# A transformer layer on one core: the fourth tile of V in the second slot instead of the first

**Profile.** The page is one execution under the profiler, slowest core; times in us unless marked ns, Lnnn a source line. Parts: engine busy times, 40 slices in busy tenths (PEclk is TensorE's granted clock), DMA queues, the critical chain, the costliest instruction groups (busy, mean ns, idle before and its releaser), DMA issues.

```text
span 1039.8 us, 15273 instructions
## 1 busy us (share of the span) xinstructions
PE 1028.0 (99%) x4966; PEld 871.7 (84%) x4966; DVE 794.1 (76%) x2153; ACT 510.6 (49%) x1170; POOL 475.6 (46%) x370
## 2 busy tenths in 40 slices
PE   8999999999999999999999999999999999999997
PEld 7888888888888888888888888888888878888885
DVE  6776767787888888888888999876466697478776
ACT  6465555655556556555555455552422441342443
POOL 5254224333443433433524645441379675658632
PEclk9999999999999999999999999999999999999999
DMA  8887676767666656666565455511021012011013
GB/s 263 283 267 228 205 227 201 213 200 210 200 203 175 189 186 193 198 197 183 160 196 162 148 160 163 160 50 41 1 82 41 0 41 69 13 36 46 11 41 121
DMA packets 95807, 149.89 MB, mean 144 GB/s; under 512 B 9201, under 2 KB 60401, under 8 KB 95729
## 3 DMA queue, kind: packets, MB, share of 16 engines
q1 hardware_dynamic: 88816, 136.35, 42.8%
q10 hardware_dynamic: 6912, 12.59, 4.2%
HBM read 94.37 MB, written 54.53 MB: 143 GB/s over the span
## 4 chain that ended last, share of the span: by engine, by line
PE 91%; DVE 3%; POOL 2%; issue 1%; DMA 1%; SPq 1%; ACT 0%; POOLq 0%; ACTq 0%; DVEq 0%
PE ps L1595 67%; PE ps L1629 11%; PE ps L1835 10%; SPq L498 1%; PE ps L1754 1%; PE ps L1651 1%; POOL raw L698 1%; POOL work L806 1%; DMA raw<-in_w_q 1%; DVE work L1453 1%; POOL work L800 0%; DMA fraw<-in_w_gate 0%; DVE mid_lo L1149 0%; PE ps L1756 0%; DVE raw L1477 0%
## 5 line engine op out<-in xcount | busy, mean ns | idle before, releaser
L674 POOL TENSOR_TENSOR pt_lo<-pt_lo,pt_hi 128x512 fp32r<-128x512 f32 (+1 forms) x128 | 200.0, 1585 | 269.4 <-ACT pt_hi L936 268.0
L1042 ACT ACTIVATE probs<-probs,negmax 128x128 f32<-128x128 f32 (+3 forms) x256 | 141.9, 556 | 178.3 <-DVE negmax L1326 178.3
L1595 PE MATMUL ps<-xt_hi,wa_lo 128*128 128x512 f32 x348 | 136.2, 391 | 0.0
L1595 PE MATMUL ps<-xt_lo,wa_hi 128*128 128x512 f32 x348 | 136.0, 391 | 0.0
L1595 PE MATMUL ps<-xt_hi,wa_hi 128*128 128x512 f32 x348 | 135.8, 390 | 0.0
L1299 DVE STREAM_TRANSPOSE turned<-probs 128x256 f32<-128x256 f32 (+1 forms) x384 | 133.7, 379 | 2.2
L1321 DVE CUSTOM_DVE_ANT_0 probs<-ps,mask 128x256 f32<-128x256 f32 (+2 forms) x192 | 103.4, 552 | 2.1 <-issue 0.5
L1595 PE MATMUL ps<-wd_hi,mid_hi 128*128 128x512 f32 x256 | 100.7, 393 | 0.0
L698 POOL TENSOR_SCALAR raw<-fraw,nthr 128x512 f32<-128x512 f32 x48 | 83.7, 1749 | 35.5 <-DVE wa_hi L1224 14.3
L1595 PE MATMUL ps<-wd_hi,mid_lo 128*128 128x512 f32 x256 | 99.7, 389 | 0.0
L1595 PE MATMUL ps<-wd_lo,mid_hi 128*128 128x512 f32 x256 | 99.6, 389 | 0.0
(11 more groups left out here) (248 smaller groups left out, 2372.3 us busy)
## 6 DMA issues: line engine op xcount, KB each, us to landing
aside<-turned SPq DMA_DIRECT2D x64, 640.0 KB, 3.0
pt_lo<-aside SPq DMA_DIRECT2D x256, 160.0 KB, 3.2
v_aside<-stage SPq DMA_DIRECT2D x16, 512.0 KB, 5.0
vals<-v_aside SPq DMA_DIRECT2D x64, 128.0 KB, 4.0
resid<-in_x_t SPq DMA_DIRECT2D x16, 256.0 KB, 5.5
raw<-in_w_q SPq DMA_DIRECT2D x16, 256.0 KB, 4.5
fraw<-in_w_up ACTq DMA_DIRECT2D x16, 256.0 KB, 4.3
raw<-in_w_dense SPq DMA_DIRECT2D x16, 256.0 KB, 5.2
```

Of the source, the lines that this page charges most:

```text
L674: nc.gpsimd.tensor_tensor(to, to.bitcast(F32), in_quarters(pt_hi[:, :], lo, hi).bitcast(F32), ALU.subtract).then_inc(pt_split, 1)
L1042: nc.scalar.activation(t, t, ACT.Exp, bias=negmax[:, n % 2, i:i + 1], scale=SCALE, accum_out=rowsum[:, n % 2, i:i + 1]).then_inc(exp_done, 1)
L1595: last = mm(bank_ap, w, v, start=n == 0, stop=n == len(terms) - 1)
```

**Starting point.**

| what | before |
|---|---|
| time, median of 3 (lowest to highest) | 1043.43 us (1041.49 to 1044.11) |
| profiled execution: its time, its span | 1041.63 us, 1039.8 us |
| TensorE busy (matmul) | 1028.0 us, 99% |
| VectorE, ScalarE, GpSimd busy | 76%, 49%, 46% |
| chain that ended last | TensorE 91%, VectorE 3%, GpSimd 2% |
| mean granted TensorE clock | 0.996 |
| store `v_aside<-stage`, 512 KB | 5.0 us from issue to landing, median of 16 |
| fetch `vals<-v_aside`, 128 KB | 4.0 us from issue to landing, median of 64 |

**Task.**

```python
q = einsum('bsh,he->bse', x, w_q)        # x: 4 x 512 x 512, 16 heads of 128, 4 groups
k, v = split(einsum('bsh,he->bse', x, w_kv), 2)   # 4 groups of 128 each
scores = einsum('bqgpd,bkgd->bgqpk', q, k) * SCALE, causal mask
ctx = einsum('bgqpk,bkgd->bqgpd', softmax(scores), v)
x = layernorm(x + ctx @ w_dense)
up, gate = x @ ternary(W_up).T, x @ ternary(W_gate).T       # 2048 wide
x = layernorm(x + (silu(up) * gate) @ ternary(W_down).T)
```

**Change tried.** In slot 0 TensorE no longer projects tile 3 of batch 0 (the tuples are batch, tile, slot, place); it projects it in slot 1, behind the query projection. Its fetch goes from the early list of slot 1 to the list behind that slot's probabilities.

```diff
-        for b, t, s, at in ((0, 1, 0, behind), (0, 2, 0, behind), (0, 3, 0, behind), (1, 0, 2, amid), (1, 1, 2, behind),
+        for b, t, s, at in ((0, 1, 0, behind), (0, 2, 0, behind), (0, 3, 1, amid), (1, 0, 2, amid), (1, 1, 2, behind),
...
-            early_fetches = {1: ((0, 0), (0, 1), (0, 2), (0, 3)), 3 * HPG + 1: ((3, 3),)}
-            fetches = {4: ((1, 0), (1, 1)), 5: ((1, 2), (1, 3)), 7: ((2, 0), (2, 1)), 8: ((2, 2), (2, 3)),
+            early_fetches = {1: ((0, 0), (0, 1), (0, 2)), 3 * HPG + 1: ((3, 3),)}
+            fetches = {1: ((0, 3),), 4: ((1, 0), (1, 1)), 5: ((1, 2), (1, 3)), 7: ((2, 0), (2, 1)), 8: ((2, 2), (2, 3)),
                        11: ((3, 0), (3, 1)), 12: ((3, 2),)}
```

**Forecast.** The prediction took TensorE, busy for 99% of the span, to bound the kernel. It summed -3.7 (bank wait and slow matmuls) + 2.5 (new wait) + about 0.8 (slow matmuls) = -0.4 us, so 1043.0 us, range 1040.3 to 1045.3.

**Effect.** New time over old: 1.0057, so slower.

| what | before | after |
|---|---|---|
| time, median of 6 | 1042.64 us (1040.44 to 1044.11) | 1048.36 us (1047.63 to 1049.76) |
| ratio, 95% interval | | 1.0057 [1.0043, 1.0072] |
| profiled execution: its time, its span | 1041.63 us, 1039.8 us | 1048.03 us, 1046.2 us |

The change makes the kernel 5.7 us slower. The span of the trace grew by 6.4 us, and all of it lies ahead of 57.03 us. First the waits of TensorE in the kernel after, over the whole span: engine, line, waited for: us in total, times, longest.

A forecast was written before the change was run, and what follows sets the result against it.

The forecast's parts named there:

- What TensorE gains by having its bank free: First slot's V projections: the 1.85 us PSUM wait and some slow matmuls go, up to 3.7 us, product ready at 42.3 us.
- The new wait: Ahead of the first PV product: TensorE waits 2 to 3 us for the fourth V tile's fetch, starting at 44 to 46.
- a fetch issued at 41.5 us and 2.6 to 5 us to land: Fourth V tile's fetch, behind the four loads of turned probabilities: issued at about 41.5 us, landing 2.6 to 5 us later.
- the tile's store then starts at about 36 us: Fourth V tile's store to DRAM: starts at about 36 us, after VectorE frees the tile at about 35 us.
- 5.5 us for a V store and 3.6 from the turned store to its loads: Transfers ahead of the fourth fetch: its store takes some 5.5 us; probability loads go out 3.6 us after their store.
- The slow matmuls behind the new wait: Behind the wait for the fourth V tile: perhaps slow matmuls, some 1.5 us, counted half as about 0.8 us.
- The rival named for slower: Fourth fetch shares DMA engines with loads, lands near 47 us, slow matmuls follow: 1045.9 us; slower by over 0.3% had 0.04.
- -3.7 + 2.5 + 0.8: Whole sum in us: bank wait and slow matmuls saved, new wait for the fetch, half-weighted slow matmuls; total -0.4 us.
- the 1.4 us of slow matmuls: Fourth V tile's twelve matmuls in the first slot: 4.15 us where a later tile takes 2.72; perhaps saved by the move.

**Why the prediction was wrong.**

The main cause: the first PV product waits for the last fetch of V, and the change puts that fetch behind the loads of the second head's probabilities in SyncE's one order, and the tile's store behind the store of the same head's transposed (turned) probabilities, for which those loads wait (the turned store below). TensorE waits 7.6 us for the fetch where it waited 1.85 us for a PSUM bank, and the product and the matmuls behind it then take 2.63 us longer at the lower clock. Each half of the change makes the kernel slower by itself. With only the fetch moved, the kernel took 1048.35 us, against 1041.79 before. With the tile moved and its fetch ahead of the loads it took 1046.53 us, against 1042.06. With the tile in the first slot and the fetch ahead of the loads, though behind the turned store, it took 1041.90 us, the time of the kernel before.

What TensorE gains by having its bank free was forecast rightly: it would be ready for the product at 42.3 us instead of 46.0, and was at 42.12, of which 0.3 us come from an earlier start of that trace. The 3.7 us are won and then wait at the next gate.

The new wait was seen, but forecast at 2 to 3 us, with the product at 44 to 46 us; it was 7.63 us, with the product at 49.75. The forecast's own figures, a fetch issued at 41.5 us and 2.6 to 5 us to land, give 1.8 to 4.2 us, so its 2 to 3 were too narrow, but this was not what it missed by. The step that failed was "the tile's store then starts at about 36 us". It followed VectorE alone. VectorE was even sooner (turned probabilities at 33.6 us, the fourth tile split at 34.3), but SyncE sent the turned store at 40.09 and the fourth tile's store at 40.67. It stood at the third tile's fetch, which waits for that tile's store; this went out at 32.81 us and landed at 39.44. The forecast had left the third tile where it was. But the kernel's rule stores the last tile of a slot only in the next slot, and with the fourth tile gone from the first slot the third is the last there: its store, sent before 28.5 us in the kernel before, now stood behind four loads of probabilities and four of x. From there the steps of the forecast hold: loads 4.2 us behind the turned store (3.6 forecast), the fetch behind them, landing after 3.6 us. With the third tile's store sent ahead of the x loads, at 30.78 us, the kernel took 1045.57 us, 2.8 us less than the changed kernel, with the turned store out 2.7 us sooner. No run puts that store back to where it was before.

Taking the hold away is not enough. With all four fetches behind the probabilities the turned store went out at 33.85 us, but took 7.2 us to land instead of 4.2, and the kernel took 1047.50 us. So without the hold the transfers went out closer together and took longer, and little was gained. Even with the queue read rightly the sum would have come out low, by a smaller amount: the forecast's rows give 5.5 us for a V store and 3.6 from the turned store to its loads, and in the changed kernel these took 6.63 and 4.2, 1.7 us more in all.

The slow matmuls behind the new wait were put at 1.5 us with a weight of one half. They came, and cost 2.63 us: the granted clock was 0.50 of 2.4 GHz from 49.7 to 55.2 us. With 32 spare matmuls in the idle time the clock stayed at 1.00, and from the product to the next scores it took 4.79 instead of 7.28 us; the time fell by only 0.6 us, to 1047.79, as the fetch took 5.1 us to land instead of 3.6. The Trainium skill, page "TensorE: Matmul & The Clock Gate", section "What's actually happening", says that "the default state is throttled, and activity releases the throttle"; the trace agrees, with 0.50 behind the idle time.

The rival named for slower was a fetch that shares the DMA engines with the loads, lands near 47 us and has slow matmuls behind it, for 1045.9 us. The slow matmuls came, but the fetch was not late by sharing: it landed in 3.6 us, inside the forecast's 2.6 to 5, and had gone out at 46.07 us where 41.5 was forecast. So this rival too lacked the hold, and was 2.5 us short. In all: 3.73 us later at the product, and 2.63 us of clock, make the 6.36 us by which the next scores are late, where -3.7 + 2.5 + 0.8 was forecast for the whole.

**What to carry to other kernels.**

When work moves between slots, follow its data through the queue of the engine that issues its transfers, instruction by instruction: a transfer starts when everything ahead of it in that order has been issued, each with its own wait, and not when its data are ready. Here a store that was ready at 33.6 us went out at 40.09. And look at what a rule of the kernel does to the neighbours of what is moved: it was the third tile's store, not the moved one's, that held the queue. A last input of a product belongs ahead of transfers that wait for something else: with the tile in the first slot that one place was worth 6.5 us (1041.90 against 1048.35). With the tile in the second slot it was worth 1.8 us (1046.53 against 1048.36): there the fetch waits for its own tile's store. And time won on the engine that bounds the kernel counts only up to its next wait.

**What the runs showed of the hardware that was not expected.**

The same idle time did not always lower the clock. In the kernel before, TensorE idles 1.85 us ahead of the fourth V tile, and the granted clock is 0.54 from 28.3 to 32.0 us; in the kernel before with its fourth fetch ahead of the loads, it idles 1.91 us at the same place and the clock stays at 1.00. The rows of these stretches, first of the kernel before, then of the other:

```profile
28.30:32.00 3.70, 3.70 (x13) 3.02 (x12) 0.00 (x0) 0.58 (x1) 0.00 (x0) 0.54 1.00 349
```

```profile
28.30:32.00 3.70, 3.70 (x21) 3.23 (x20) 1.32 (x7) 0.59 (x1) 0.00 (x0) 1.00 1.06 341
```

These two kernels give TensorE the same work up to there. So the 1.4 us of slow matmuls that the prediction read from one trace of the kernel before need not be in every execution.

A store of 512 KB to DRAM took from 3.1 us (the kernel before, issued at 84.55 us) to 8.0 us (the fourth tile's, issued at 34.09 us in the kernel before with its fetch behind the loads). What made the difference was not tested.
